# Unequal chunks of tiles, and the scaled tiles of the middle chunks transposed by DMA

### Which function is being tuned?

```python
x = x + attn(layernorm(x))         # x: (2, 8192, 1024) f32
x = x + ffn(layernorm(x))

def attn(x):                       # 16 heads, window of 64 rows, 16 values per head
    disp = (x @ W_disp)  -> (B, 16, T, 16);   val = (x @ W_val) -> (B, 16, T, 64)
    strain = disp_win - disp[:, :, :, None, :]          # (B, 16, T, 64, 16)
    bond   = gelu(strain @ W_strain + rel_emb @ W_pos) @ W_bond
    damage = sigmoid(gelu(strain @ W_dmg + b_dmg) @ W_dmg_out + b_dmg_out)
    weights = softmax(where(causal, bond - 10 * damage, -inf))
    return (weights @ val_win) @ W_cproj

def ffn(x):
    xr, xk = mix of x and the row before it, by mu_r and by mu_k
    return sigmoid(xr @ W_r.T) * (square(relu(xk @ W_k.T)) @ W_v.T)
```

### What does the change do?

The chunks get 2, 4, 4, 2, 2 and 2 tiles. In a chunk of two tiles a ring step still holds 2048 elements, for four offsets of 512 instead of two of 1024, so that a bond step is four GELUs; `lg` takes two offset groups per pair of steps into 256 columns. The first-norm tiles 2 to 15 and the second-norm tiles 0 to 13 are transposed by a DMA from `s_tok` straight to their place (28 tiles; the other ones stay on TensorE and ScalarE); `s_tok` becomes two buffers, and `s_y` gets a padded pitch. The first chunk's projections become four groups of 320 columns. In the scheduler the background work of all tiles has rank 20 instead of one that grows with the tile, and the window in which rank decides goes from 0.3 to 0.15 us.

```diff
-NCH = 4
-NG = 64
+TILES = (2, 4, 4, 2, 2, 2)
+NCH = len(TILES)
+FIRST = [sum(TILES[:c]) for c in range(NCH)]
+BASE = [16 * t for t in FIRST] + [16 * NTILE]
+NGR = BASE[NCH]
 NR = 6
+LW = 64 + 128 * TILES[0]
 DW = 64 + 512
 EB_P = NH * 256
 EB_SLOT = 128 * EB_P
+YP = 16 + 256
...
+CHUNK = [c for c in range(NCH) for _ in range(TILES[c])]
+
+
+def group(G):
+
+
+    c = max(k for k in range(NCH) if BASE[k] <= G)
+    g, n = divmod(G - BASE[c], 4 * TILES[c])
+    half, q = divmod(n, 2 * TILES[c])
+    return c, g, 1 - half, q
+
+
+def by_dma(st):
+
+    return FIRST[1] <= st[1] if st[0] == "lns" else HALO < st[1] < FIRST[-1]
+
+
+LANDING = {"trd": 4.5, "yrd": 4.5, "ldx": 5.0, "vst": 3.0, "dump": 3.5, "read": 3.0, "ldv": 3.3, "ldx1": 3.0, "ldx2": 4.5, "out": 3.0}
...
+            begun = (("sub", BASE[c - 1] + 4),) if c and ts == 0 else ()
+            if t >= 4:
+                add(("ldx", t), "sp", 0.1, (("lns", t - 1 if t > 4 else 0),) + begun)
+                add(("ln", t), "dve", 1.8, (("ldx", t), ("lns", t - 2)), (), (), 0.0, 10.0)
             else:
-                add(("ldx", t), "sp", 0.1, (("lns", t - 1 if t > 4 else 0),) + ((("sub", NG * (c - 1) + 4),) if ts == 0 else ()))
-                add(("ln", t), "dve", 1.8, (("ldx", t), ("lns", t - 2)), (), (), 0.0, 10.0)
+                add(("ln", t), "dve", 1.8, ((("lns", t - 2),) if t > 0 else ()) + begun, (), (), 6 + 2 * (t + 1), 10.0)
             add(("rs", ("ln", t)), "pool", 1.1, (("ln", t),), (), (), 0.0, 0.0)
-            add(("lns", t), "dve", 0.82, (("rs", ("ln", t)),), ("tok", f"lnfm{k}") if c else ("tok",), (), 0.0, 10.0)
-            add(("trl", t), "pe", 1.0, (("lns", t),), ("Q",), ("tok",), 0.0, 10.0)
-            add(("lnev", t), "act", 1.03, (("trl", t),), (), (("trl", t),), 0.0, 10.0)
+            add(("lns", t), "dve", 0.82, (("rs", ("ln", t)),), ("T", f"lnfm{k}") if c else ("T",), (), 0.0, 10.0)
+            if by_dma(("lns", t)):
+                add(("trd", t), "sp", 1.2, (("lns", t),), (), (("lns", t),))
+            else:
+                add(("trl", t), "pe", 1.0, (("lns", t),), ("Q",), (("lns", t),), 0.0, 10.0)
+                add(("lnev", t), "act", 1.03, (("trl", t),), (), (("trl", t),), 0.0, 10.0)
+            turned = ("trd", t) if by_dma(("lns", t)) else ("lnev", t)
             for h in range(2):
-                add(("val", t, h), "pe", 2.25, (("lnev", t),) + ((("sub", 4 + 4 * ts),) if c == 0 else ()),
+                add(("val", t, h), "pe", 2.25, (turned,) + ((("sub", 4 + 4 * ts),) if c == 0 else ()),
...
-            p = 20 + 0.5 * t
+            p = 20.0
...
+            y = () if t % 2 else ("y",)
+            if by_dma(("ln2s", t)):
+                add(("yrd", t), "sp", 1.2, (("ln2s", t),), y, (("ln2s", t),))
+            else:
+                add(("ytr", t), "pe", 1.0, (("ln2s", t),), ("Q",) + y, (("ln2s", t),), 0.0, p)
+                add(("yev", t), "act", 1.03, (("ytr", t),), (), (("ytr", t),), 0.0, p)
...
-        at, key, held = min((x for x in can if x[0] < first + 0.3), key=lambda x: (rank(x[1]), x[0]))
+        at, key, held = min((x for x in can if x[0] < first + 0.15), key=lambda x: (rank(x[1]), x[0]))
...
-    s_tok = sb(ctx, "s_tok", [128, C], BF16)
+    s_tok = {k: sb(ctx, f"s_tok{k}", [128, C], BF16) for k in ("T0", "T1")}
...
+    TRNO = {st: i + 1 for k in ("T0", "T1") for i, st in enumerate(st for st in TOK if by_dma(st) and USE[st][0] == k)}
+
+    def read_by(st):
+
+        if by_dma(st):
+            return l_tr[USE[st][0]], 16 * TRNO[st]
+        k = ("trl", st[1]) if st[0] == "lns" else ("xytr",) if st[1] == HALO else ("ytr", st[1])
+        return full[USE[k][0]], USE[k][1]
+
+    def turned(st):
+
+        if by_dma(st):
+            return l_tr[USE[st][0]], 16 * TRNO[st]
+        k = ("trl" if st[0] == "lns" else "ytr", st[1])
+        return free[USE[k][0]], USE[k][1]
+
...
+    def room_for(e, st):
+
+        t = st[1]
+        if st[0] == "lns" and t >= FIRST[1] + 2 and t % 2 == 0:
+
+            k = ("dsd", CHUNK[t - 1], (t - 2 - FIRST[CHUNK[t - 1]]) // 2, 1)
+            e.wait_ge(full[USE[k][0]], USE[k][1])
+            e.wait_ge(full[USE[("val", t - 1, 1)][0]], USE[("val", t - 1, 1)][1])
+        elif st[0] == "ln2s" and t % 2 == 0 and t > 0:
+
+            e.wait_ge(v_mix, t)
+        elif st[0] == "ln2s" and t == 0:
+            e.wait_ge(full[USE[("val", TILES[0] - 1, 1)][0]], USE[("val", TILES[0] - 1, 1)][1])
...
+    def offset(G, i):
+
+
+        c, g, _, q = group(G)
+        return 16 * g + (8 * (q % 2) + q // 2 if TILES[c] == 4 else q) + 4 * i
...
+            elif nm in ("trd", "yrd"):
+
+                if nm == "trd":
+                    st = ("lns", t)
+                    dst, row, pitch, off, _ = normed(t)
+                else:
+                    st = ("ln2s", t)
+                    dst, row, pitch, off = s_y, 8 * YP, YP, 16 + 128 * (t % 2)
+                e.wait_ge(v_tok, TOKNO[st])
+                room_for(e, st)
+                e.dma_start(out=AP(dst[:, :].tensor, off, [[row, 128], [pitch, 8], [1, 128]]), in_=s_tok[USE[st][0]][:, :],
+                            transpose=True).then_inc(l_tr[USE[st][0]], 16)
...
+                w, n, j0 = 128 * TILES[c], 8 // TILES[c], offset(G, 0)
                 d = s_D[c % 2][:, :].tensor
                 row = 4 * DW
-                e.tensor_tensor(AP(s_ring[:, :].tensor, ring(G), [[NR * 2048, 128], [1024, 2], [512, 2], [1, 512]]),
-                                AP(d, 2 * pi * DW + 1 + j0, [[row, 128], [4, 2], [DW, 2], [1, 512]]),
-                                AP(d, 2 * pi * DW + 64, [[row, 128], [0, 2], [DW, 2], [1, 512]]),
+                e.tensor_tensor(AP(s_ring[:, :].tensor, ring(G), [[NR * 2048, 128], [2 * w, n], [w, 2], [1, w]]),
+                                AP(d, 2 * pi * DW + 1 + j0, [[row, 128], [4, n], [DW, 2], [1, w]]),
+                                AP(d, 2 * pi * DW + 64, [[row, 128], [0, n], [DW, 2], [1, w]]),
...
-                        j = 16 * g + 8 * (q % 2) + q // 2 + 4 * i
-                        at = s_ring[:, ring(G) + 1024 * i:ring(G) + 1024 * i + 1024]
+                    w = 256 * TILES[c]
+                    for i in range(2048 // w):
+                        j = offset(G, i)
+                        at = s_ring[:, ring(G) + w * i:ring(G) + w * i + w]
                         k = e.activation(out=at, in_=at, func=AF.Gelu, bias=s_pcols[:, j:j + 1])
-                        if i:
-                            k.then_inc(a_act, 1)
```

More of the change, by code:

```diff
@@ L57, in plan @@
         add(("wdsev", i), "dve" if i % 2 else "act", 0.7, (("wds", i),), (), (("wds", i),))
-    for G in range(NCH * NG):
-        c, m = G // NG, G // 2
+    for G in range(NGR):
+        (c, g, pi, q), m = group(G), G // 2
         before = (("gelu", G - NR),) if G >= NR else (("wds", 7), ("posev",))
-        if G % NG == 0:
-            before += tuple(("dsdev", c, hf, pi) for hf in (0, 1) for pi in (0, 1)) if c else tuple(("dsd0ev", k) for k in range(5))
+        if G == BASE[c]:
+            before += tuple(("dsdev", c, hf, k) for hf in range(TILES[c] // 2) for k in (0, 1)) if c else tuple(("dsd0ev", k) for k in range(4))
@@ L64, in plan @@
         add(("sub", G), "dve", 1.19, before, (f"ring{G % NR}",))
-        add(("gelu", G), "act", 1.95 if G % 16 < 8 else 2.16, (("sub", G),), (), (), 0.0, 60.0)
+        add(("gelu", G), "act", 1.95 if pi else 2.16 if TILES[c] == 4 else 2.3, (("sub", G),), (), (), 0.0, 60.0)
         if G % 2:
             before = (("gelu", G),)
[L68 to L78, removed]
+            if q == 1 and not pi:
+                before += (("tanh", c, g),)
+            elif q == 1 and (c, g) != (0, 0):
+                before += (("comb", c, g - 1) if g else ("comb", c - 1, 3),)
@@ L80, in plan @@
+            add(("lg", m), "pe", 0.8 if TILES[c] == 4 else 1.1, before, (), (f"ring{(G - 1) % NR}", f"ring{G % NR}"), 0.0, 0.0)
+        if q == 2 * TILES[c] - 1 and pi:
+            before = (("lg", m),) + ((("snorm", FIRST[c - 1] - 1),) if c >= 2 else ())
+            add(("tanh", c, g), "act", 0.28 * TILES[c], before, (), (), 0.0, 0.0)
+        elif q == 2 * TILES[c] - 1:
+            add(("comb", c, g), "dve", 0.3 * TILES[c], (("lg", m), ("tanh", c, g)), (), (), 0.0, 0.0)
     for c in range(NCH):
-        for ts in range(-1 if c == 0 else 0, 4):
-            t = 4 * c + ts
+        for ts in range(-1 if c == 0 else 0, TILES[c]):
+            t = FIRST[c] + ts
@@ L104, in plan @@
         if c == 0:
-            for k in range(5):
-                add(("dsd0", k), "pe", 2.2, tuple(("lnev", t) for t in range(-1, 4)) + (("wdsev", 6), ("wdsev", 7)), ("Q",), (), 0.0, 5.0)
+            for k in range(4):
+                add(("dsd0", k), "pe", 1.6, tuple(("lnev", t) for t in range(-1, TILES[0])) + (("wdsev", 6), ("wdsev", 7)), ("Q",), (), 0.0, 5.0)
                 add(("dsd0ev", k), "dve", 0.7, (("dsd0", k),), (), (("dsd0", k),), 0.0, 5.0)
     for c in range(NCH):
-        for ts in range(4):
```

(123 more changed lines are left out.)

94 lines of the change are left out of this document (38 added, 56 removed).

### What does the profiler show before the change?

One profiled execution on the slowest core, in us unless ns is written; L12 is line 12 of the kernel. 1 busy time (PEld: TensorE's weight loads), 2 busy tenths in 40 slices (PEclk: granted clock), 3 DMA queues, 4 the chain that ended last, 5 costly groups with the idle time before them and its releaser, 6 DMA issues.

```text
span 845.4 us, 12004 instructions; the slowest of 8 cores (835.4 to 845.4 us)
## 1 busy us (share of the span) xinstructions
PE 543.6 (64%) x3817; PEld 262.3 (31%) x3817; DVE 625.2 (74%) x826; ACT 656.0 (78%) x585; POOL 128.4 (15%) x127
## 2 busy tenths in 40 slices
PE   1865657224347565883664977658587787596966
PEld 1422123002113232431232423234243254343643
DVE  5485547566997878789997877998989887755551
ACT  0387789999999699999996999999989994310321
POOL 2412300000022100020131210003503002020112
PEclk9787878555669686896785999759889699698989
DMA  7866991100039415020176123304524600787011
GB/s 150 132 97 150 170 231 43 43 1 1 0 85 193 97 31 107 1 75 1 51 129 145 37 89 76 63 0 84 127 65 87 126 2 26 154 181 133 2 49 50
DMA packets 119376, 69.45 MB, mean 82 GB/s; under 512 B 101955, under 2 KB 103379, under 8 KB 119060
## 3 DMA queue, kind: packets, MB, share of 16 engines
q1 hardware_dynamic: 111940, 57.25, 29.2%
q0 software_dynamic: 7376, 11.44, 9.3%
HBM read 44.33 MB, written 19.01 MB: 75 GB/s over the span
## 4 chain that ended last, share of the span: by engine, by line
ACT 26%; PE 24%; DVE 20%; issue 14%; DMA 10%; SPq 3%; POOL 1%; DVEq 1%; ACTq 0%; POOLq 0%
ACT s_ring L861 13%; ACT s_ring L856 9%; DVE s_ring L660 8%; PE ps_q L1087 6%; PE ps_q L1068 6%; DMA VALbuf<-s_stage 5%; PE ps_q L1099 3%; PE ps_q L1112 3%; PE ps_x L1018 2%; DVE s_xk L745 2%; DVE s_mx L687 2%; DMA s_xt<-xs 2%; DVE s_bst L607 2%; SPq L556 2%; DMA s_bd<-BD 2%
## 5 line engine op out<-in xcount | busy, mean ns | idle before, releaser
L660 DVE TENSOR_TENSOR s_ring<-s_D 128x2048 bf16<-128x2048 bf16 x256 | 315.7, 1267 | 65.5 <-PE ps_x L1018 64.4
L861 ACT ACTIVATE s_ring<-s_ring,s_pcols 128x1024 bf16<-128x1024 bf16 x256 | 272.2, 1147 | 1.7 <-DVE s_ring L660 1.7
L856 ACT ACTIVATE s_ring<-s_ring,s_bdmgc 128x2048 bf16<-128x2048 bf16 x128 | 248.3, 1998 | 17.6 <-DVE s_ring L660 17.6
L1018 PE MATMUL ps_x<-s_ring,s_bd 128*32 128x512 bf16 x1024 | 100.4, 476 | 173.8 <-ACT s_ring L861 93.8
L497 POOL TENSOR_TENSOR s_rs<-s_ve,s_mhalf 128x1 f32<-128x1 f32 (+2 forms) x34 | 32.1, 945 | 442.5 <-DVE s_ve L612 442.5
L1018 PEld LDWEIGHTS ps_x<-s_ring,s_bd 128*32 128x32 bf16 x1024 | 19.3, 99 | 233.5 <-issue 233.2
L1087 PE MATMUL ps_q<-s_xk,s_wk 128*128 128x256 bf16 x512 | 72.9, 307 | 26.6 <-DVE s_xk L745 25.6
L1068 PE MATMUL ps_q<-s_wcp,s_stage 128*128 128x512 bf16 x256 | 74.2, 446 | 12.0 <-DVE s_stage L719 12.0
L485 POOL TENSOR_TENSOR s_x<-s_th,s_x 128x512 f32<-128x512 f32 x32 | 44.3, 1390 | 189.9 <-DVE s_th L763 189.8
L1087 PEld LDWEIGHTS ps_q<-s_xk,s_wk 128*128 128x128 bf16 x512 | 54.9, 110 | 47.6 <-issue 33.8
L1112 PE MATMUL ps_q<-s_wv,s_kact 128*128 128x512 bf16 x256 | 58.9, 379 | 5.4 <-ACT s_kact L897 4.1
(11 more groups left out here) (106 smaller groups left out, 686.8 us busy)
## 6 DMA issues: line engine op xcount, KB each, us to landing
s_x<-xs SPq DMA_DIRECT2D x19, 512.0 KB, 6.2
out<-s_x SPq DMA_DIRECT2D x16, 512.0 KB, 2.7
s_xt<-xs SPq DMA_DIRECT2D x13, 512.0 KB, 5.2
VALbuf<-s_stage SPq DMA_DIRECT2D x16, 256.0 KB, 4.1
s_v<-VALbuf SPq DMA_DIRECT2D x16, 256.0 KB, 3.7
Ebuf<-s_w SPq DMA_DIRECT2D x16, 256.0 KB, 4.0
s_wval<-W_val POOLq DMA_DIRECT2D x8, 256.0 KB, 9.9
s_wcp<-W_cproj POOLq DMA_DIRECT2D x8, 256.0 KB, 16.6
```

The source lines that it names most:

```text
L660: e.tensor_tensor(AP(s_ring[:, :].tensor, ring(G), [[NR * 2048, 128], [1024, 2], [512, 2], [1, 512]]), AP(d, 2 * pi * DW + 1 + j0, [[row, ...
L856: e.activation(out=at, in_=at, func=AF.Gelu, bias=s_bdmgc[:, 0:1]).then_inc(a_act, 1)
L861: k = e.activation(out=at, in_=at, func=AF.Gelu, bias=s_pcols[:, j:j + 1])
L1018: i = e.matmul(ps_x[32 * cg:32 * cg + 32, 512 * ht:512 * ht + 512], s_bd32[:, pi * 128 + v * 32:pi * 128 + v * 32 + 32], s_ring[:, at:at + ...
```

### How long did it take before?

| | |
|---|---|
| median of 3 runs | 847.99 us |
| the profiled execution's own time | 847.08 us |
| its span on the slowest core | 845.4 us (835.4 to 845.4 over the cores) |
| ScalarE (ACT) busy | 656.0 us, 78% of the span |
| VectorE (DVE) busy | 625.2 us, 74% |
| TensorE (PE) busy | 543.6 us, 64% |
| GpSimd (POOL) busy | 128.4 us, 15% |
| chain that ended last | ACT 26%, PE 24%, DVE 20%, issue 14%, DMA 10% |

### What was predicted before the run?

ScalarE was taken to bound the kernel from first to last GELU. Terms of -33 (last pair), -12 (softmax, leftovers), -5 (start) and +17 us (ring) summed to -33 us, before some waits at two chunk borders: 815 us, range 790 to 838.

### Faster or slower?

The kernel now needs 2.8% less time.

The changed kernel takes 825.63 us (median of 4 runs, 822.02 to 827.67) against 848.43 us for the kernel before beside it (4 runs): ratio 0.9724, 95% interval 0.967 to 0.9778. The predicted 815 us lay 11 us lower; the time is inside the range of 790 to 838 us.

What follows compares the result with a forecast made beforehand.

Steps and rivals of the forecast that it cites:

- The start, -5 us: Ahead of the first GELU: the start loses part of the 10.7 us of its 64 four-tile projections, taken as 5 us.
- The ring, +17 us: From first to last GELU: dearer short GELUs and moved-in work, less evacuations taken by DMAs, lengthen it by about 17 us.
- 24 us by short GELUs: In the ring: 64 bond groups as four GELUs of 512 add 128 instructions of about 0.19 us, 24 us.
- 18 us by work that moves in from the tail and two more exponentials: In the ring: some 10 us of evacuations and activations from the tail's pair, some 8 us of exponentials and table loads.
- 25 us off for the transposing DMAs: In the ring: DMAs take away 28 evacuations of 1.03 us, some 25 us of them inside the stage.
- The tail, -45 us: Behind the last GELU: one pair fewer saves some 33 us, half the softmax and less left over some 12 us.
- one pair of tiles (33 us): In the tail: the last chunk's two pairs follow each other, so with one pair left some 33 us go.
- 12 us for half the softmax and less left over: In the tail: half a chunk's softmax and less left from the chunk before give some 12 us more, an estimate.
- The way it could end slower: At the start: short first chunk leaves no time to prepare four tiles behind weight loads; some 860 us, slower at 0.07.
- five, of 9.9 us each: Behind the weight loads: five waits like the 9.9 us for which one staging store was said to hold ScalarE.

### Why was the prediction right, and which of its steps failed?

**The main cause.** The kernel is 2.8% faster because the tail behind the last GELU falls from 144.5 to 111.2 us, and the start ahead of the first GELU by 6.2 us, while the ring between them grows by only 19.5 us. The tail needs two parts of the change at once, the small last chunks and the scheduler's new ranks and window: with a last chunk of four tiles put back it is 145.2 us and the kernel takes 865.57 us (ratio to before 1.0227, 1.0187 to 1.0268); with only the old ranks and window put back it is 130.4 us and the time 843.34 us (0.9913, 0.9879 to 0.9946). The new ranks and window alone, in the kernel with four chunks, leave a tail of 147.7 us and cost time (858.62 us; 1.0089, 1.0051 to 1.0128). The transposing DMAs are not needed for it: with all tiles turned on TensorE the tail is 107.9 us.

**The start, -5 us: right.** The first projections fall from 64 matmuls in 10.74 us to 32 in 4.52 us, and the first GELU starts 6.2 us earlier.

**The ring, +17 us: near in its sum, one term wrong.** The prediction gave ScalarE 42 us more to do (24 us by short GELUs, 18 us by work that moves in from the tail and two more exponentials) and took 25 us off for the transposing DMAs. The short GELUs were sized well: 24 us forecast, 25 us measured (four of 512 elements 2.52 us of busy time, two of 1024 2.13 us, 64 times). The Trainium skill ("ScalarE: Activation LUTs", section "What ACT_TABLE_LOAD costs") gives for a ScalarE instruction with a pointer as bias about 280 ns and 0.833 ns an element, less 93 ns where two follow each other; by that, an estimate of 613 ns for 512 elements, and the trace has 630 ns. The failing term is the DMAs, credited with 25 us of ScalarE time inside the ring. They do take 24.0 us of work away from it, but time comes only from an engine that stays fed. With all tiles turned on TensorE again the kernel takes 825.79 us and its ring 676.6 us, beside 675.2 us with the DMAs: ScalarE idles 22.5 us more with them. At the median of the eight cores it idles 19.9 us more for 24.3 us less work, and by the ratios to before (0.9781 and 0.9724, with overlapping intervals) the DMAs are worth about 5 us, not 25.

Some 14 us of the idling are staging that waits for TensorE, 12.3 us of it once: at the first chunk border a transposing DMA lands after 17.1 us, where 3.1 us is the median, behind weight loads that keep the DMA engines 97% busy. The other 8 us are ScalarE waiting for VectorE's subtraction, 3.3 us of it right behind that border, where VectorE stood still for 24.1 us. With the four tiles that are made there (first-norm tiles 2 to 5) alone turned on TensorE the ring is 662.4 us and the kernel takes 815.03 us (0.9657, 0.9619 to 0.9696), and the wait for the subtraction falls from 17.0 to 10.6 us. So most of the idling hangs on that one border; the some 6.5 us that are left (31.9 against 25.3 us) no run isolated.

The sum came out near because two misses met, which was luck. Without the DMAs ScalarE has 37.4 us more to do in the ring than before (651.3 against 613.9 us; 42 us forecast), but is idle for 25.3 instead of 41.8 us, which the forecast did not have; the DMAs then changed 24.0 us of work into 22.5 us of idling.

**The tail, -45 us: right sign, too large.** It was put together from one pair of tiles (33 us) and 12 us for half the softmax and less left over. Measured is 33.3 us (36.9 us at the median of the cores). The pair is the gain, and the 12 us are the term that failed: before, the last chunk's two pairs begin their mixing 76.4 and 109.6 us behind the last GELU, and the changed kernel's only pair 74.9 us behind it. The first pair of the last chunk thus comes 1.5 us earlier (5 us at the median of the cores). That fits with what is left over: behind the last GELU there still are the activations of three pairs' feed-forward parts, 12 of the 32 instructions on ScalarE before and after.

The prediction had no term for the ranks at all. With the window, they decide whether the pair ahead of the last two, the sixth of eight, is mixed ahead of the last GELU (4.5 us before it) or behind it (23.0 us after, old ranks and window), and the last pair then comes 21 us later. A small chunk ahead of the last one is needed for it as well: with chunks of 2, 4, 4, 4 and 2 tiles, under the new ranks, the sixth pair mixes 22 us behind the last GELU, the tail is 132.4 us and the time 835.59 us (0.9861, 0.9823 to 0.9899), although its ring is 11.9 us shorter.

**The way it could end slower.** The prediction named waits of ScalarE at the border to the second chunk, behind the weight loads: five, of 9.9 us each. One came, of 12.3 us, and it was behind a transposing DMA and not behind a store. The 9.9 us were misread: in the chain of waits they are the time that a staging store took to land, and ScalarE itself stood still for 3.7 us of them.

What stays open: why the ring with a last chunk of four is no shorter than the changed kernel's (675.4 us) though ScalarE has 11.7 us less to do in it. It waits 11.4 us at the border to that chunk instead, for TensorE's projection and VectorE's subtraction, and why these came late there no run tests. Every change of a chunk or rank makes a new plan for all engines, and no run separates that from the parts themselves. Nor does any run undo the second buffer of the scaled tile, or set rank and window apart.

### What carries over to other kernels?

A serial tail is worth shortening by smaller last pieces even if they cost the bound engine some time (33 us won for 25 us of dearer instructions, which the small pieces elsewhere share), but look at what the piece before leaves behind the end: here 21 us hung on whether an older pair's work was placed ahead of it. Work moved from a bound engine to the DMA queues counts only where the data still arrive in time: 24 transposing DMAs after the weight loads were worth 10.8 us, and four more behind the loads took about half of that away by the measured times, and all of it by the traces. Test the parts of a scheduled kernel together, since a setting of rank and window that loses 0.9% with one chunking carried 1.9 points of the gain with another.

### What did the runs show of the hardware?

A transposing DMA of 128x1024 bf16 (256 KB) from SBUF to SBUF lands in 3.1 us at the median, where the plain store of 256 KB to DRAM takes 4.0 us; the Trainium skill ("Advanced Engine Details and Errata", section "X-Bar Transpose (TRN2)") says that such DMAs are as fast as regular ones, and the trace does not speak against it, though the two go to different memories. The longest of the 14 first-norm ones took 19.0 us, issued at 57.1 us while the weights were loading:

```profile
DMA to landing us min/median/max: 3.1/3.1/19.0
```
